# First attention of a four-stage kernel: the query projection in two halves, the routing products later in the order, and the values' copies out of PSUM on VectorE

## The chip, the core and the metric

The kernel runs on one core of a Trainium2 chip. The core has TensorE (PE in the profile; its weight loads are PEld), VectorE (DVE), ScalarE (ACT), GpSimd (POOL) and a queue that only issues transfers (SP). Each engine runs its own list of instructions strictly in order and waits on semaphores that other engines raise. Matrix products land in PSUM, eight banks of 512 fp32 columns; VectorE and ScalarE read them from there. The metric is device microseconds (us) for one execution.

## The reference, cut to what matters

Sixteen sequences of 112 rows of width 256 pass through four stages: attention over a context of 375 rows with 16 heads, a mixture of experts, a second attention, a second mixture of experts. The change touches the first stage alone, and the routing for the second stage that is computed beside it:

```python
x = x + _L0_xattn_ref(_layernorm(x), ctx, ctx, mask, wq, wk, wv, wo)
x = x + _L0_ffn_ref(_layernorm(x), wr, w1, b1, w2, b2)
# _L0_xattn_ref, per sequence (B = 16) and head (H = 16, width 16)
xq, xk, xv = q @ wq, k @ wk, v @ wv
attn = softmax(xq @ xk.T / 4 + mask)
out  = (attn @ xv) @ wo
# start of _L0_ffn_ref: the router
logits = x @ wr.T
vals, idx = top_k(logits, 2)              # two of 8 experts for each row
pos = cumsum(mask_of_idx, axis=0) - 1     # place of each row in its expert's list
```

## The kernel before, in words

Every projection is three products of a high and a low part (`three`, line 323), each part written as fp32r, to keep fp32 accuracy. One sequence is called a batch here, with index b from 0 to 15.

**The main loop.** The loop `batch_order` runs over 256 + 48 steps n = 16 b + h; a step is called "step h of batch b". Every engine walks the same steps, each with its own lag, so that the heads pass through a pipeline:

- TensorE at step n transposes the weights of head n-3 (`head_transposes`, L437) and then computes the scores of head n (`head_scores`, L429). Every fourth step it multiplies four heads with the values (`heads_values`, L449).
- VectorE at step n subtracts the mask from the scores of head n-1 and takes the minimum (`head_min`, L1218).
- ScalarE at step n copies the transposed weights of head n-4 out of PSUM (`head_copy`, L781) and takes the exponential of head n-2 (`head_exp`, L775).

**The work around the heads.** In between, written out by hand at fixed steps, each batch prepares later batches: the values of batch b+1 (`project_v`, steps 4, 6 and 7 on TensorE, three groups of six products; `v_out`, L753, copies each out of PSUM on ScalarE at steps 5, 7 and 8), the keys of batch b+2 (`project_k`, steps 12 and 14; high part on ScalarE, L745, low part on VectorE, `k_lo`, L1210: the first half at step 14, the second at step 0 of the next batch), and in odd batches the queries of a later pair of sequences (`project_q`, step 15: twelve products in one block; `q_hi` on ScalarE at the next step 0, `q_lo` on VectorE at step 1). Step 9 of ScalarE also splits the next context (`context_hi`, L729), whose low part is made on GpSimd (`context_lo`, L1564). The finished batch b-1 is turned (`values_turned`, L1224, step 5), scaled (step 6) and turned back (`values_returned`, L1237, step 7) on VectorE, multiplied with wo on TensorE (`project_out`, L400, step 8) and added to x on VectorE (`x_added`, L1241, step 9).

**Two PSUM banks for all of this.** The heads keep six banks. Everything else (projections, x transposes, router products) shares banks 6 and 7 through `Banks.use`, which hands them out strictly in turn: the k-th user gets bank 6 or 7 by parity, and TensorE waits for the semaphore of whoever empties the user two places earlier. So one more user shifts who waits for whom.

**Routing beside the heads.** The router's logits of batch b-2 are a small product on TensorE at step 1 (`route_logits`, L342). The batches are grouped in chunks of 4, 4, 4, 3 and 1; when the last of a chunk has its logits, two lists of small VectorE steps start (`Route`, lines 964 to 1076), and `advance` runs two of them at the end of each step. One of them needs a product on TensorE, the counts (`route_counts`, L348 to L355, step 11 of batches 5, 9 and 13 for the first three chunks; the last two chunks have fixed late steps that the change leaves alone). A VectorE step that needs the counts is placed only after them.

Of the kernel before, what the change touches and what calls it, by code (L numbers as in the profile page):

```python
# [67 lines left out]
def build_kernel(nc, x, ctx_n, ctx_t, mask, bmask, wq, wk, wv, wo, wrt, w1, b1, w2, b2, gw, v1, v2, v3, const, out):  # L68
    top = ExitStack()
    with top:  # L70
# [223 lines left out]
        def logits_step(b):  # L294

            return divmod(H * (b + 2) + 1 if b < B - 2 else H * (b + 1) + H - 1, H)

# [4 lines left out]
        def counts_due(step, n=0):  # L302

            late = {3: H * B + 7, 4: H * (B + 1) + 8}
            at = {c: late.get(c, H * (b0 + nb + 1) + 11) for c, (b0, nb) in enumerate(CHUNKS0)}
            return next((c for c in at if at[c] + n == H * step[0] + step[1]), None)
# [25 lines left out]
        def full(bk):  # L332
            return mfull[bk - 6]
# [24 lines left out]
        def pe_attention0(e):  # L358
# [6 lines left out]

            def project_q(p):

                bk = pe_bank(e, ("q", p), ql_done, p + 1)
                if p == 0:
                    e.wait_ge(w_lo, 2)  # L370
                e.wait_ge(xl_done, 2 * p + 2)
                xh, xl = (v.rearrange("p k b s -> p k (b s)") for v in (XH[:], XL[:]))
                for g in range(2):
                    m = three(ps[:, bk, g * 2 * S:(g + 1) * 2 * S],
                              [((wqh[:, k, g * 128:(g + 1) * 128], wql[:, k, g * 128:(g + 1) * 128]), (xh[:, k, :], xl[:, k, :]))
                               for k in range(2)], e)
                m.then_inc(full(bk), 1)

# [76 lines left out]
            for b in range(2):  # L455
                project_x(b)
            project_q(0)
            for c in range(3):
# [3 lines left out]
            for b in (2, 3):  # L462
                project_x(b)
            project_q(1)
            for b, h in batch_order():
# [12 lines left out]
                if b % 2 and b + 3 < B:  # L478
                    if h in (9, 10):
                        project_x(b + 3 + h - 9)  # L480
                    if h == 15:
                        project_q(b // 2 + 2)
                if 1 <= b <= B:
# [234 lines left out]
        def act_attention0(e):  # L718
# [15 lines left out]

            def q_hi(p):
                bk = ready(e, ("q", p))
                if p:
                    e.wait_ge(d_qw, 64 * p)
                e.activation(QH, ps[:, bk, 0:4 * S].rearrange("p (g s) -> p g s", g=2), ACT.Copy, scale=-0.25).then_inc(qh_done, 1)

# [5 lines left out]

            def v_out(b, c):
                bk = ready(e, ("v", b, c))
                if b == 0 and c == 0:
                    e.wait_ge(setup, 3)  # L750
                if b >= 2:
                    e.wait_ge(pv_done, 4 * (b - 1))
                e.activation(VV[:, b % 2, c, :, 0:HD], ps[0:KC, bk, 0:D].rearrange("p (h d) -> p h d", d=HD),  # L753
                             ACT.Copy).then_inc(v_done, 1)
# [34 lines left out]
            for b in range(2):  # L789
                x_hi(b)  # L790
            q_hi(0)
            for c in range(3):
                v_out(0, c)
# [5 lines left out]
            q_hi(1)  # L799
            for b, h in batch_order():  # L800
# [3 lines left out]
                if 0 <= n - 2 < N:  # L804
                    head_exp(n - 2)
                if b and b % 2 == 0 and b + 2 < B and h == 0:
                    q_hi(b // 2 + 1)
                if b + 1 < B and h in (5, 7, 8):
                    v_out(b + 1, (5, 7, 8).index(h))
                if b + 2 < B:  # L810
# [363 lines left out]
        def dve_attention0(e):  # L1174
# [25 lines left out]

            def q_lo(p):
                bk = 6 + banks.at["q", p][0]
                e.wait_ge(qh_done, p + 1)
                e.scalar_tensor_tensor(out=QL, in0=ps[:, bk, 0:4 * S].rearrange("p (g s) -> p g s", g=2), scalar=-0.25, in1=QH,
                                       op0=ALU.mult, op1=ALU.subtract).then_inc(ql_done, 1)
# [6 lines left out]
            def head_min(n):  # L1212
                e.wait_ge(qk_done, n + 1)
                if n == 0:
                    e.wait_ge(negm_done, 1)
                if n >= 4:
                    e.wait_ge(exp_done, n - 3)
                e.tensor_tensor_reduce(out=NS[:, n % 4, :], in0=ps[0:S, n % 3, 0:KEYS], in1=negm[:], scale=1.0, scalar=3.0e38,  # L1218
                                       op0=ALU.add, op1=ALU.min, accum_out=MN[:, n % 4:n % 4 + 1]).then_inc(min_done, 1)

            def values_turned(b):
# [36 lines left out]
            for b in range(2):  # L1258
                x_lo(b)
            q_lo(0)  # L1260
            e.memset(ps[:, 5, :], 1.0).then_inc(pvo_done, 1)
# [10 lines left out]
            for b in (2, 3):  # L1272
                x_lo(b)
            q_lo(1)
            routes = []
            for b, h in batch_order():
                n = b * H + h
                if 0 <= n - 1 < N:
                    head_min(n - 1)
                if b and b % 2 == 0 and b + 2 < B and h == 1:  # L1280
                    q_lo(b // 2 + 1)
                if b == 2 and h == 2:
# [440 lines left out]
        def sp_attention0(e):  # L1723
# [301 lines left out]
```

## Time and profile before

| | us |
|---|---|
| median of 3 runs (1050.4 to 1053.37) | 1051.49 |
| the profiled execution | 1052.4 |
| its span in the trace | 1050.6 |

The first attention fills the span from about 33 to 358 us. The page's busy shares over the whole span are PE 88%, DVE 66%, ACT 52%, POOL 44%. A busy share is an average over four stages; in the timelines, the bracket at a row's end says how long the engine was idle before the instruction and whose result ended that idle time. Two rows of one engine may overlap a little, since the next instruction starts while the last one finishes, so the cost of an instruction to its queue is the distance to the next start.

### The profile page before, as it was taken

How to read it: one execution, taken by the hardware profiler on the slowest of the kernel's cores; microseconds unless marked ns; L12 is line 12 of the kernel's file. 1: busy time of each engine (PE TensorE's matmuls, PEld its weight loads, DVE VectorE, ACT ScalarE, POOL GpSimd, SP SyncE). 2: the span in 40 equal slices, each digit the busy share in tenths (PEclk: the TensorE clock that was granted, in tenths of full speed). 3: DMA queues.
4: the chain of work that ended last, by engine and by line, in shares of the span. 5: the costliest groups of instructions: out<-in, count | busy, mean ns of one | idle time of the engine just before them, and what ended most of it. 6: DMA issues, size and time to landing. Idle time of an engine off the chain costs nothing. (4 is left out here: it accounts for less than half of the span.)

```text
span 1050.6 us, 22845 instructions
## 1 busy us (share of the span) xinstructions
PE 923.2 (88%) x7879; PEld 841.5 (80%) x7879; DVE 692.6 (66%) x1947; ACT 543.5 (52%) x1208; POOL 466.5 (44%) x446
## 2 busy tenths in 40 slices
PE   5889999999999749999899939863999999999997
PEld 4678778878887538999899927652999999999987
DVE  6456676675666647777677628775767777787443
ACT  3677888887888635555555415421323433343220
POOL 2022235243413236666566642475255455545514
PEclk8899999999999959999899969975999999999999
DMA  7878787886875166667766576545353345335101
GB/s 191 169 206 190 198 210 199 237 200 178 201 171 145 31 192 192 177 175 189 186 172 175 139 172 196 178 140 183 127 146 96 102 124 119 97 113 131 21 4 23
DMA packets 110037, 160.22 MB, mean 153 GB/s; under 512 B 11600, under 2 KB 98992, under 8 KB 107984
## 3 DMA queue, kind: packets, MB, share of 16 engines
q1 hardware_dynamic: 95968, 140.16, 49.2%
q0 software_dynamic: 13936, 18.33, 8.9%
q8 instruction: 78, 1.28, 0.5%
q14 instruction: 55, 0.45, 0.1%
HBM read 103.45 MB, written 56.96 MB: 153 GB/s over the span
## 5 line engine op out<-in xcount | busy, mean ns | idle before, releaser
L323 PE MATMUL ps<-XGH,WH 128*128 128x280 f32 (+1 forms) x768 | 223.0, 290 | 13.5 <-ACT GT L847 10.0
L323 PE MATMUL ps<-XGL,WH 128*128 128x280 f32 (+1 forms) x768 | 222.1, 289 | 0.0
L323 PE MATMUL ps<-XGH,WL 128*128 128x280 f32 (+1 forms) x768 | 221.7, 289 | 0.0
L1218 DVE CUSTOM_DVE_ANT_0 NS<-ps,negm 112x375 f32<-112x375 f32 x256 | 137.8, 545 | 91.6 <-PE ps L429 90.7
L1606 POOL TENSOR_TENSOR HTL<-GT,HTH 128x280 fp32r<-128x280 f32 x112 | 117.6, 1050 | 173.0 <-DVE HTH L1346 173.0
L323 PEld LDWEIGHTS ps<-XGH,WH 128*128 128x128 f32 x768 | 148.5, 193 | 18.1 <-ACT GT L847 14.2
L775 ACT ACTIVATE PP<-NS,MN 112x375 f32<-112x375 f32 x256 | 156.8, 613 | 4.2 <-DVE MN L1218 3.6
L323 PE MATMUL ps<-WH,HTH 128*128 128x256 f32 (+1 forms) x536 | 152.4, 284 | 1.4 <-DVE YY L1361 1.4
L323 PE MATMUL ps<-WL,HTH 128*128 128x256 f32 (+1 forms) x536 | 150.5, 281 | 0.0
L323 PE MATMUL ps<-WH,HTL 128*128 128x256 f32 (+1 forms) x536 | 149.9, 280 | 0.0
L323 PEld LDWEIGHTS ps<-XGH,WL 128*128 128x128 f32 x768 | 148.6, 193 | 0.0
L323 PEld LDWEIGHTS ps<-XGL,WH 128*128 128x128 f32 x768 | 148.3, 193 | 0.0
L437 PE MATMUL ps<-cst,PP 112*125 112x112 f32 x768 | 135.3, 286 | 11.5 <-ACT PP L775 10.8
L437 PEld LDWEIGHTS ps<-cst,PP 112*125 112x125 f32 x768 | 111.6, 191 | 32.0 <-ACT PP L775 27.5
L1346 DVE CAST HTH<-GT 128x280 fp32r<-128x280 f32 x256 | 118.9, 467 | 18.6 <-ACT GT L847 12.5
L781 ACT ACTIVATE PT<-ps 125x336 f32<-125x336 f32 x256 | 115.7, 452 | 17.5 <-PE ps L437 16.8
L850 ACT ACTIVATE GT<-ps 128x280 f32<-128x280 f32 x128 | 51.9, 405 | 130.2 <-PE ps L323 125.7
L429 PE MATMUL ps<-KST,QST 96*112 96x376 f32 x256 | 104.6, 410 | 4.5 <-DMA KST<-k_scratch 2.9
L323 PEld LDWEIGHTS ps<-WH,HTH 128*128 128x128 f32 (+1 forms) x536 | 99.1, 185 | 2.0 <-DVE YY L1361 1.8
L323 PEld LDWEIGHTS ps<-WL,HTH 128*128 128x128 f32 (+1 forms) x536 | 99.3, 185 | 0.0
L323 PEld LDWEIGHTS ps<-WH,HTL 128*128 128x128 f32 (+1 forms) x536 | 99.2, 185 | 0.0
L1564 POOL TENSOR_TENSOR CL<-CT,CH 128x752 fp32r<-128x752 f32 x14 | 25.0, 1789 | 150.1 <-ACT CH L729 150.1
(214 smaller groups left out, 1871.4 us busy)
## 6 DMA issues: line engine op xcount, KB each, us to landing
WG<-in_v SPq DMA_DIRECT2D x48, 512.0 KB, 3.7
KST<-k_scratch SPq DMA_DIRECT2D x48, 376.0 KB, 5.4
WG<-in_w SPq DMA_DIRECT2D x32, 512.0 KB, 5.0
k_scratch<-KHL SPq DMA_DIRECT2D x64, 188.0 KB
CT<-in_ctx_t SPq DMA_DIRECT2D x32, 375.0 KB, 6.8
xg_scratch<-zero SPq DMA_DIRECT2D x8, 1289.8 KB, 9.6
xg_scratch<-zero SPq DMA_DIRECT2D x16, 586.2 KB, 8.7
XG<-xg_scratch SPq DMA_DIRECT2D x14, 536.0 KB, 3.7
```

What stands on the lines that cost most here:

```text
L323: m = e.matmul(out_ap, l, r, start=n == 0, stop=n == len(steps) - 1)
L429: e.matmul(ps[0:S, n % 3, 0:KP], QST[0:ROWS_KQ, b // 2 % 2, up, j, o:o + S], KST[0:ROWS_KQ, b % 2, j, :], start=True, stop=True).then_inc( ...
L437: t = e.transpose(ps[0:KC, 3 + n % 2, c * S:(c + 1) * S], PP[:, n % 4, c * KC:(c + 1) * KC], ident[0:S, 0:S])
L775: e.activation(PP[:, n % 4, :], NS[:, n % 4, :], ACT.Exp, bias=MN[:, n % 4:n % 4 + 1], scale=-1.0).then_inc(exp_done, 1)
L781: e.activation(PT[:, n % NPT, :], ps[0:KC, 3 + n % 2, 0:3 * S], ACT.Copy).then_inc(cp_done, 1)
L850: e.activation(GT[:, gi % 3, :], ps[:, 2 * gi % 4, 0:HALF], ACT.Silu).then_inc(g_act[1], 1)
L1218: e.tensor_tensor_reduce(out=NS[:, n % 4, :], in0=ps[0:S, n % 3, 0:KEYS], in1=negm[:], scale=1.0, scalar=3.0e38, op0=ALU.add, op1=ALU.min, ...
L1346: e.tensor_copy(HTH[:, f, cols], g).then_inc(hh[layer], 1)
L1564: e.tensor_tensor(CL[:], CT[:, b % 2, :, :], CH[:], ALU.subtract).then_inc(cl_done, 1)
L1606: e.tensor_tensor(HTL[:, f, cols], GT[:, gi % 3, :], HTH[:, f, cols], ALU.subtract).then_inc(hl_pool[layer], 1)
```

## The change

Four edits, all in the first attention.

1. `project_q` makes half of the queries per call (six products into a bank of its own). In the loop the first half stays at step 15 of odd batches, the second moves to step 0 of the next batch, behind `heads_values`. `q_hi` and `q_lo` are called per half, at steps 0 and 1 on ScalarE and steps 1 and 2 on VectorE. There is one more user of the two shared banks per pair of sequences.
2. `logits_step` moves the router's logits from step 1 to step 3 for the first fourteen batches; the lists of VectorE steps start two steps later with them.
3. `counts_due` moves the counts from step 11 to step 14 for the first three chunks.
4. The values' copies of batches 1 to 15 move from ScalarE to VectorE, at the same steps 5, 7 and 8, right behind `head_min`. Those of batch 0 stay on ScalarE.

```diff
-            return divmod(H * (b + 2) + 1 if b < B - 2 else H * (b + 1) + H - 1, H)
+            return divmod(H * (b + 2) + 3 if b < B - 2 else H * (b + 1) + H - 1, H)
...
-            at = {c: late.get(c, H * (b0 + nb + 1) + 11) for c, (b0, nb) in enumerate(CHUNKS0)}
+            at = {c: late.get(c, H * (b0 + nb + 1) + 14) for c, (b0, nb) in enumerate(CHUNKS0)}
...
-                bk = pe_bank(e, ("q", p), ql_done, p + 1)
+                bk = pe_bank(e, ("q", p, g), ql_done, 2 * p + g + 1)
...
-                for g in range(2):
-                    m = three(ps[:, bk, g * 2 * S:(g + 1) * 2 * S],
...
+                three(ps[:, bk, 0:2 * S], [((wqh[:, k, g * 128:(g + 1) * 128], wql[:, k, g * 128:(g + 1) * 128]), (xh[:, k, :], xl[:, k, :]))
...
                     if h == 15:
-                        project_q(b // 2 + 2)
+                        project_q(b // 2 + 2, 0)
+                if b and b % 2 == 0 and b + 2 < B and h == 0:
+                    project_q(b // 2 + 1, 1)
...
-                if b and b % 2 == 0 and b + 2 < B and h == 0:
-                    q_hi(b // 2 + 1)
-                if b + 1 < B and h in (5, 7, 8):
-                    v_out(b + 1, (5, 7, 8).index(h))
+                if b and b % 2 == 0 and b + 2 < B and h in (0, 1):
+                    q_hi(b // 2 + 1, h)
...
+            def v_out(b, c):
+                bk = ready(e, ("v", b, c))
...
+                e.tensor_copy(VV[:, b % 2, c, :, 0:HD], ps[0:KC, bk, 0:D].rearrange("p (h d) -> p h d", d=HD)).then_inc(v_done, 1)
...
                 if 0 <= n - 1 < N:
                     head_min(n - 1)
-                if b and b % 2 == 0 and b + 2 < B and h == 1:
-                    q_lo(b // 2 + 1)
+                if b + 1 < B and h in (5, 7, 8):
+                    v_out(b + 1, (5, 7, 8).index(h))
+                if b and b % 2 == 0 and b + 2 < B and h in (1, 2):
+                    q_lo(b // 2 + 1, h - 1)
...
             def write_q(p):
-                e.wait_ge(ql_done, p + 1)
+                e.wait_ge(ql_done, 2 * p + 2)
```

**TensorE at the end of batch 5**, from the last product of the second half of the keys (step 14) into the query block (step 15). KHL is the keys' high and low parts, XH, XL and w_qh, w_ql those of x and wq, r_m the routing masks; `kl_done` is raised by `k_lo`, `xt2` by ScalarE's copy of a transposed x. Before:

```order
L323 MATMUL ps<-CH,w_kl 128x376
L437 MATMUL ps<-cst,PP 125x112 [waits cp_done,exp_done]
L437 MATMUL ps<-cst,PP 125x112 x2
L429 MATMUL ps<-KST,QST 112x376 [waits min_done]
L323 MATMUL ps<-XH,w_qh 128x224 [waits xl_done,xt2]
L323 MATMUL ps<-XL,w_qh 128x224
L323 MATMUL ps<-XH,w_ql 128x224
```

After the change:

```order
L323 MATMUL ps<-CH,w_kl 128x376
L348 MATMUL ps<-r_m,cst 112x32 [waits r_sel,xt2]
L351 MATMUL ps<-r_m,cst 112x24
L351 MATMUL ps<-r_m,cst 112x16
L351 MATMUL ps<-r_m,cst 112x8
L434 MATMUL ps<-cst,PP 125x112 [waits cp_done,exp_done]
L434 MATMUL ps<-cst,PP 125x112 x2
L426 MATMUL ps<-KST,QST 112x376 [waits min_done]
L323 MATMUL ps<-XH,w_qh 128x224 [waits xl_done,kl_done]
L323 MATMUL ps<-XL,w_qh 128x224
L323 MATMUL ps<-XH,w_ql 128x224
```

The counts now stand between the keys and the queries and take a turn of the two banks, so the query block waits for `kl_done`, the low part of the keys just made, where it waited for `xt2`.

**VectorE at steps 5 and 6 of batch 5.** The two ISA rows are one `head_min`; OT is the turned attention output, OS and ON its scaling; r_sel, r_l, mx and tq belong to the routing lists. Before:

```order
L1218 ISA NS,MN<-ps,negm 112x375 [waits exp_done,qk_done]
L1218 ISA MN 112x1
L1224 STREAM_TRANSPOSE OT<-ps 128x512 [waits pv_done]
L964 TENSOR_TENSOR r_sel<-r_sel,tq 112x32 [waits rv]
L972 SCALAR_TENSOR_TENSOR r_l<-r_sel,lg 112x32 [waits rv]
L1218 ISA NS,MN<-ps,negm 112x375 [waits exp_done,qk_done]
L1218 ISA MN 112x1
L1230 RECIPROCAL OS<-OT 128x16 [waits pvo_done]
L1232 TENSOR_TENSOR ON<-OT,OS 128x2x8x16 [waits rv]
L976 TENSOR_REDUCE mx<-r_l 112x4 [waits rv]
L964 TENSOR_TENSOR r_sel<-r_l,mx 112x32 [waits rv]
```

After the change:

```order
L1218 ISA NS,MN<-ps,negm 112x375 [waits exp_done,qk_done]
L1218 ISA MN 112x1
L1227 COPY VV<-ps 125x16x16 [waits pv_done,mfull0]
L1232 STREAM_TRANSPOSE OT<-ps 128x512 [waits pv_done]
L976 TENSOR_REDUCE mx<-lg 112x4 [waits rv,lg2]
L964 TENSOR_TENSOR r_sel<-lg,mx 112x32 [waits rv]
L1218 ISA NS,MN<-ps,negm 112x375 [waits exp_done,qk_done]
L1218 ISA MN 112x1
L1238 RECIPROCAL OS<-OT 128x16 [waits pvo_done]
L1240 TENSOR_TENSOR ON<-OT,OS 128x2x8x16 [waits rv]
L964 TENSOR_TENSOR r_sel<-r_sel,cst 112x32 [waits rv]
L976 TENSOR_REDUCE tq<-r_sel 112x4 [waits rv]
```

A copy of the values, which waits for a product on TensorE (`mfull0`), stands ahead of the turning of the last batch's output; the routing steps stand two steps later, so that the pair that a step ran at step 3 now runs at step 5.

## Rows read from the trace of the kernel before

**Rows 1.** What TensorE waited for from 74 to 358 us (total, times, longest).

```profile
PE ps L437 <- ACT PP L775: 8.7, 34, 0.4
```

**Rows 2.** Windows: batches 5, 7, 9 and part of 9; busy us, granted clock.

```profile
136.92:159.39 22.47, 20.89 (x227) 18.14 (x226) 17.92 (x74) 18.33 (x46) 7.86 (x10) 1.00 0.91 216
...
178.96:199.98 21.02, 20.12 (x219) 17.36 (x218) 14.29 (x50) 17.90 (x45) 10.23 (x13) 1.00 0.89 236
219.87:244.09 24.22, 22.63 (x229) 19.72 (x228) 17.64 (x75) 18.46 (x46) 7.87 (x10) 0.93 0.76 182
...
235.80:239.30 3.50, 3.50 (x35) 3.24 (x34) 0.91 (x4) 1.29 (x3) 0.00 (x0) 0.58 1.08 336
```

**Rows 3.** ScalarE in batch 6: start, duration, instruction, idle time before it.

```profile
161.06 0.45 ACT L781 ACTIVATE PT<-ps 125x336 f32<-125x336 f32 x1 [0.34 <-PE ps L437]
...
165.36 0.38 ACT L753 ACTIVATE VV<-ps 125x256 f32<-125x256 f32 x1 [0.79 <-PE ps L323]
...
170.82 0.45 ACT L781 ACTIVATE PT<-ps 125x336 f32<-125x336 f32 x1 [0.42 <-PE ps L437]
```

**Rows 4.** Window: values' stretch of batch 6; PE, PEld, DVE, ACT, POOL busy.

```profile
165.36:170.50 5.14, 5.14 (x58) 4.64 (x57) 2.97 (x11) 5.04 (x12) 0.02 (x1) 1.00 0.95 211
```

**Rows 5.** Group of the x split's low part: count, busy us, mean ns, idle before.

```profile
L1198 DVE TENSOR_TENSOR XL<-ps,XH 128x224 fp32r<-128x224 f32 x14 | 5.4, 383 | 0.6 <-ACT XH L733 0.6
```

**Rows 6.** VectorE at the turn to batch 6 and at its step 9.

```profile
158.48 0.54 DVE L1210 TENSOR_TENSOR KHL<-ps,KHL 128x376 fp32r<-128x376 f32 x1
...
170.50 0.42 DVE L1241 TENSOR_TENSOR X<-ps,X 112x256 f32<-112x256 f32 x1 [1.20 <-PE ps L400]
```

**Rows 7.** TensorE: first query product, transposes behind the block, product with wo.

```profile
157.81 0.27 PE L323 MATMUL ps<-XH,w_qh 128*128 128x224 f32 x1
...
159.14 0.48 PE L437 MATMUL ps<-cst,PP 112*125 112x112 f32 x3
...
169.35 1.12 PE L400 MATMUL ps<-wos,OR 128*112 128x256 f32 x4
```

**Rows 8.** VectorE in batch 5, from step 5 to step 10.

```profile
142.44 0.71 DVE L1224 STREAM_TRANSPOSE OT<-ps 128x512 f32<-128x512 f32 x1
...
143.38 0.55 DVE L1218 CUSTOM_DVE_ANT_0 NS<-ps,negm 112x375 f32<-112x375 f32 x1
...
146.76 0.55 DVE L1218 CUSTOM_DVE_ANT_0 NS<-ps,negm 112x375 f32<-112x375 f32 x1
...
148.03 0.42 DVE L1241 TENSOR_TENSOR X<-ps,X 112x256 f32<-112x256 f32 x1 [0.71 <-PE ps L400]
...
149.15 0.67 DVE L1061 TENSOR_TENSOR gate<-mx 112x4 f32<-112x4 f32 x1
149.74 0.53 DVE L1218 CUSTOM_DVE_ANT_0 NS<-ps,negm 112x375 f32<-112x375 f32 x1
```

**Rows 9.** ScalarE in batch 5: first values' copy, context's split, exponential of head 9.

```profile
142.89 0.38 ACT L753 ACTIVATE VV<-ps 125x256 f32<-125x256 f32 x1 [0.53 <-PE ps L323]
...
147.06 0.86 ACT L729 ACTIVATE CH<-CT 128x752 fp32r<-128x752 f32 x1
...
150.32 0.61 ACT L775 ACTIVATE PP<-NS,MN 112x375 f32<-112x375 f32 x1 [0.44 <-DVE MN L1218]
```

**Rows 10.** GpSimd in batch 5: the context's low part.

```profile
148.01 1.79 POOL L1564 TENSOR_TENSOR CL<-CT,CH 128x752 fp32r<-128x752 f32 x1 [3.60 <-ACT CH L729]
```

**Rows 11.** TensorE in batch 5: the counts, and the transposes of head 9.

```profile
151.11 0.38 PE L348 MATMUL ps<-r_m,cst 112*112 112x32 f32 x2 [1.01 <-DVE XL L1198]
...
151.92 0.56 PE L437 MATMUL ps<-cst,PP 112*125 112x112 f32 x3
```

**Rows 12.** TensorE in batch 13: the counts, and the transposes of head 9.

```profile
317.29 0.29 PE L348 MATMUL ps<-r_m,cst 112*112 112x32 f32 x2
...
318.32 0.58 PE L437 MATMUL ps<-cst,PP 112*125 112x112 f32 x3
```

**Rows 13.** VectorE in batch 13: the addition to x.

```profile
315.38 0.42 DVE L1241 TENSOR_TENSOR X<-ps,X 112x256 f32<-112x256 f32 x1 [0.71 <-PE ps L400]
```

More of the change, by code:

```diff
@@ L364, in project_x, with project_q @@
                 pe_x_transposes(e, XN[:, b, :], bk).then_inc(full(bk), 1)
-            def project_q(p):
-                bk = pe_bank(e, ("q", p), ql_done, p + 1)
+            def project_q(p, g):
+                bk = pe_bank(e, ("q", p, g), ql_done, 2 * p + g + 1)
                 if p == 0:
@@ L372, in project_q @@
                 xh, xl = (v.rearrange("p k b s -> p k (b s)") for v in (XH[:], XL[:]))
-                for g in range(2):
-                    m = three(ps[:, bk, g * 2 * S:(g + 1) * 2 * S],
-                              [((wqh[:, k, g * 128:(g + 1) * 128], wql[:, k, g * 128:(g + 1) * 128]), (xh[:, k, :], xl[:, k, :]))
-                               for k in range(2)], e)
-                m.then_inc(full(bk), 1)
+                three(ps[:, bk, 0:2 * S], [((wqh[:, k, g * 128:(g + 1) * 128], wql[:, k, g * 128:(g + 1) * 128]), (xh[:, k, :], xl[:, k, :]))
+                                           for k in range(2)], e).then_inc(full(bk), 1)
             def project_k(b, g):
@@ L456, in pe_attention0 @@
                 project_x(b)
-            project_q(0)
+            for g in range(2):
+                project_q(0, g)
             for c in range(3):
@@ L463, in pe_attention0 @@
                 project_x(b)
-            project_q(1)
+            for g in range(2):
+                project_q(1, g)
             for b, h in batch_order():
@@ L733, in x_hi, with q_hi @@
                 e.activation(XH[:, :, b % 2, :], ps[:, bk, 0:2 * S].rearrange("p (k s) -> p k s", k=2), ACT.Copy).then_inc(xh_done, 1)
-            def q_hi(p):
-                bk = ready(e, ("q", p))
+            def q_hi(p, g):
+                bk = ready(e, ("q", p, g))
                 if p:
                     e.wait_ge(d_qw, 64 * p)
-                e.activation(QH, ps[:, bk, 0:4 * S].rearrange("p (g s) -> p g s", g=2), ACT.Copy, scale=-0.25).then_inc(qh_done, 1)
+                e.activation(QH[:, g, :], ps[:, bk, 0:2 * S], ACT.Copy, scale=-0.25).then_inc(qh_done, 1)
             def k_hi(b, g):
@@ L745, in k_hi, with v_out @@
                 e.activation(KH[:, g, :], ps[:, bk, 0:KP], ACT.Copy).then_inc(kh_done, 1)
-            def v_out(b, c):
-                bk = ready(e, ("v", b, c))
-                if b == 0 and c == 0:
+            def v_out(c):
+                bk = ready(e, ("v", 0, c))
+                if c == 0:
                     e.wait_ge(setup, 3)
-                if b >= 2:
-                    e.wait_ge(pv_done, 4 * (b - 1))
-                e.activation(VV[:, b % 2, c, :, 0:HD], ps[0:KC, bk, 0:D].rearrange("p (h d) -> p h d", d=HD),
+                e.activation(VV[:, 0, c, :, 0:HD], ps[0:KC, bk, 0:D].rearrange("p (h d) -> p h d", d=HD),
                              ACT.Copy).then_inc(v_done, 1)
@@ L790, in act_attention0 @@
                 x_hi(b)
-            q_hi(0)
+            for g in range(2):
+                q_hi(0, g)
             for c in range(3):
-                v_out(0, c)
+                v_out(c)
             context_hi(1)
@@ L798, in act_attention0 @@
                 x_hi(b)
-            q_hi(1)
+            for g in range(2):
+                q_hi(1, g)
             for b, h in batch_order():
@@ L1199, in x_lo, with q_lo @@
                                 ALU.subtract).then_inc(xl_done, 1)
[L1201 to L1204, printed above, removed]
+            def q_lo(p, g):
+                bk = 6 + banks.at["q", p, g][0]
+                e.wait_ge(qh_done, 2 * p + g + 1)
+                e.scalar_tensor_tensor(out=QL[:, g, :], in0=ps[:, bk, 0:2 * S], scalar=-0.25, in1=QH[:, g, :],
                                        op0=ALU.mult, op1=ALU.subtract).then_inc(ql_done, 1)
@@ L1219, in head_min @@
                                        op0=ALU.add, op1=ALU.min, accum_out=MN[:, n % 4:n % 4 + 1]).then_inc(min_done, 1)
+            def v_out(b, c):
+                bk = ready(e, ("v", b, c))
+                if b == 1 and c == 0:
+                    e.wait_ge(setup, 3)
+                if b >= 2:
+                    e.wait_ge(pv_done, 4 * (b - 1))
+                e.tensor_copy(VV[:, b % 2, c, :, 0:HD], ps[0:KC, bk, 0:D].rearrange("p (h d) -> p h d", d=HD)).then_inc(v_done, 1)
             def values_turned(b):
@@ L1259, in dve_attention0 @@
                 x_lo(b)
-            q_lo(0)
+            for g in range(2):
+                q_lo(0, g)
             e.memset(ps[:, 5, :], 1.0).then_inc(pvo_done, 1)
@@ L1273, in dve_attention0 @@
                 x_lo(b)
-            q_lo(1)
+            for g in range(2):
+                q_lo(1, g)
             routes = []
```

## The prediction, made before the change was run

> **What bounds the kernel now.** I read the waits of TensorE first, then windows cut at the first score product of each batch, then the timelines of batches 5, 6 and 13 engine by engine. In the list of waits the reader is to see how little TensorE waits: in 284 us of the main loop its largest wait, for ScalarE's exponentials, sums to 8.7 us in 34 pieces of at most 0.4 [rows 1]. The loop is a relay: TensorE's own instructions fill the steps with projections, and only at steps 2, 3, 10 and 11, where no projection is due, does ScalarE's chain of copy and exponential set the pace. The windows show which batches are long. Batch 7, an odd one, takes 21.02 us; batch 5, with the counts of a chunk, 22.47; batch 9, also with counts, 24.22, and there the granted clock is 0.93 [rows 2]. So 1.45 us of batch 5 belong to the counts: TensorE stands 1.01 us before them, because the bank is freed by the x split on VectorE, and resumes 0.81 after their start [rows 11].
>
> **Own time.** The profiled execution took 1052.4 us, 1.8 more than its span; the median of the runs is 1051.49, so 0.9 is taken off the sum at the end. A measurement of this kernel can tell about 0.3%, 3.2 us, from no change.
>
> **The values' copies: what ScalarE gives back.** 45 copies of 0.38 us leave ScalarE. The first of a batch finds ScalarE waiting 0.79 for TensorE, and after all three and the context's split it waits again, 0.42, for the transposes behind the product with wo [rows 3]. Between them TensorE is busy 5.14 of 5.14 us [rows 4]. The work taken away lies beside TensorE's: 0 us for the end. Were it on the path, it would be up to 45 x 0.3 = 13.5 us (a copy costs its queue some 0.08 less than it lasts, as below).
>
> **What VectorE takes.** The trace has no such copy. Nearest are two VectorE reads of PSUM: 224 columns in 0.383 us [rows 5], 376 in 0.54 [rows 6]. By the line through them 256 columns take 0.416. An instruction starts some 0.08 before the last ends (149.74 against 149.15 + 0.67 [rows 8]), so a copy costs its queue 0.34; the bounds are 0.30 and 0.46, and I take 0.34, as 256 lies near 224. In the same way a minimum costs 0.47, the transpose of the output 0.64, and a pair of routing steps 0.31 (143.38 less 142.44 + 0.64 [rows 8]).
>
> In ordinary batches (12 of the 15) this fits. The first copy waits for TensorE's product and starts where ScalarE's does, at 165.36 [rows 3]; the transpose of the last batch's output now stands behind it. From there to the addition to x at 170.50 [rows 6] VectorE is busy 2.97 of 5.14 us [rows 4]; with 0.64 and 3 x 0.34 it is 4.6, leaving 0.5. At the upper price, 5.0, it still fits. The turned-back output, with two minima and a copy behind it in that queue (2 x 0.47 + 0.34), is then ready near 168.7, before TensorE wants it at 169.35 [rows 7]. So 0 us. If the cover were gone, each 0.1 us more per batch would be 1.2 in all.
>
> In batches 5, 9 and 13 it doesn't fit, because the routing lists share these steps. Today VectorE runs in batch 5 without a pause from 142.44 to the end of the fifth minimum at 146.76 + 0.47 = 147.23, and then waits 0.71 for the addition at 148.03 [rows 8]. The order after the change has the same amount of work in that stretch (four pairs of routing steps again, the lists' first ones, since they start two steps later) and three copies. It begins when the values are there, at 142.89 [rows 9]: 142.89 + 4.79 + 1.02 = 148.70, so the addition is 0.67 late. Three more things follow.
> - The exponential of head 7 comes after the fourth minimum, which ends 0.34 + 0.31 + 0.47 (copy, pair, last minimum) earlier, at 147.58; the exponential takes its queue about 0.5 (0.61 long [rows 9]), so the context's split starts at 148.1 in place of 147.06, and GpSimd's low part runs 149.05 to 150.84 in place of 148.01 to 149.80 [rows 9, 10].
> - Behind the addition and its statistics, which take 1.12 (148.03 to 149.15 [rows 8]), VectorE comes to the next routing step at 149.82. That step has two inputs in SBUF. Today the step in that place took 0.67 and ended at 149.82, just behind GpSimd's 149.80 [rows 8, 10]. I take it that it is held until 150.85 again. With the second step of the pair the minimum of head 9 starts at 151.05, not 149.74: 1.3 late.
> - The exponential behind it moves from 150.32 [rows 9] to 151.63 and ends at 152.24; the transposes of head 9 start at 152.28, against 151.92 today behind the counts [rows 11]. Thus batch 5 is 0.36 late there, although the counts are gone from that place.
>
> Batch 13 runs 167.35 us behind batch 5 (the additions, 315.38 and 148.03 [rows 8, 13]), so its transposes come at 319.63 against 318.32 [rows 12]: 1.31. Batch 9 I take like batch 5. If the routing step weren't held, a pair would cost 0.31, the transposes would start 0.9 earlier, and the three terms would be -0.54, -0.54 and 0.41.
>
> The Trainium skill, SBUF — State Buffer, section Who interferes with whom, says that a VectorE instruction with two SBUF inputs contends with a GpSimd instruction that reads SBUF, and that the later one blocks fully. The trace agrees (0.67 us, ended with GpSimd's); by that rule the held sum stands, 7.3 us, without it 4.6.
>
> **The counts at step 14.** They cost TensorE 1.03 us in batch 13, with nothing to wait for [rows 12], and 0.81 in batch 5. There the keys' second half stands before them and no slack behind: 0.81, 1.03, 1.03.
>
> **The bank that comes with them.** In batches 5 and 9 the counts take a turn between the keys' second half and the queries, so the query block waits for the keys' low part on VectorE. That part stands behind the minimum of head 15, whose scores TensorE issues just before the queries. Both move together, so their distance can be read from today's rows: queries at 157.81 [rows 7], low part done at 158.48 + 0.54 = 159.02 [rows 6], a wait of 1.21 twice. What queues behind it on TensorE is the next transposes, which ScalarE waits for.
>
> **The query in halves.** Twelve products take 1.33 us (157.81 to 159.14 [rows 7]) before and after; six move behind one set of transposes, a score and the values. The chain that ScalarE then sets begins with the copy at 161.06, for which it waits 0.34 [rows 3]; the transposes that it waits for come behind all twelve products either way. So 0, six times; bounds are a gain of 0.66 each (4.0), if the chain could start after the first half, and nothing lost. For the transposes before that copy (0.48 long [rows 7]) must start near 160.5, so what stands between the two sets takes 160.5 - 159.14 = 1.4, and the second half starts near 157.81 + 0.66 + 1.4 = 159.9, when its bank has been free since 159.02. Two reads of 224 columns in place of one of 448 add 0.1 us or so to two queues that wait there.
>
> **The logits at step 3.** They fill a wait of up to 0.4 for an exponential [rows 1] in place of another such wait: 0. Bounds: 0.1 gained per batch, or 0.38 lost, the length of two small products [rows 11], if the wait were gone.
>
> **Sum.** Batch 5: 0.36 + 0.81 + 1.21 = 2.4; batch 9: 0.36 + 1.03 + 1.21 = 2.6; batch 13: 1.31 + 1.03 = 2.3; together 7.3. 1052.4 + 7.3 - 0.9 = 1058.8. I leave the clock as it is: in batch 9 TensorE runs 3.5 us at a granted clock of 0.58 [rows 2], most of it at 1.2 GHz, the lower of its two levels, which costs about 3.5 x 0.42 = 1.5 us; the new waits could bring this to batch 5, or a shift could spare it in batch 9.
>
> **Rivals.**
> - The routing step isn't held by GpSimd: 4.6 us, 1056.1. For it: the split of the context may move less than I think.
> - No measurable change. VectorE's slack absorbs the copies also in the three batches. Then batch 5 loses today's 1.45 [rows 2] and gets 0.81 + 1.21: 0.6; batch 9 0.8, batch 13 0.4 at most: 1.8, or 1053.3. Against it: VectorE's pause there is 0.71 now [rows 8], and the copies need 1.02 plus a later start of 0.45.
> - Faster. ScalarE and not TensorE ends the stretch of the values: it is busy 5.04 of 5.14 there [rows 4]. Then up to 0.3 us per copy come off the path; 13.5 - 7.3 = 6.2 faster, 1045.3. It decides from 0.23 us per copy on (7.3 + 3.2 over 45). Against it stands the wait of 0.42 at 170.82 [rows 3].
> - Slower still. The copy on VectorE lasts so long that ordinary batches lose too: beyond 0.5 us of queue the slack is gone; at 0.6 each of 12 batches loses 0.3: 3.6 more, 1062.4. Against it: both neighbours [rows 5, 6].
>
> **How the numbers follow.** Forecast (held) 0.42, not held 0.18, no change 0.22, faster 0.10, slower still 0.08. So slower by over 0.3% (above 1054.6) is 0.68, within it 0.22, faster 0.10. The predicted time is 1058.8. The range leaves out the faster case, most of the slower-still one and what little of the no-change case lies below its middle: 1052 to 1061.5, which also takes in the clock's 1.5 us on either side of the first three.
>
> **What would show it.** Ordinary odd batches keep 21.0 us. In batch 5 the first row of the values' copies on VectorE starts near 142.9 and lasts 0.42; the addition to x waits for no product of TensorE; the routing step behind it is long and ends with GpSimd's; the transposes of head 9 wait about 1.6 us for an exponential. The first query product of batches 5 and 9 shows a wait of about 1.2 for KHL, where batches 7 and 11 show none. The prediction is wrong if ordinary batches change by more than 0.2, if the copies last under 0.3 or over 0.5, or if the clock falls in other batches.

## The result, and the profile after

The changed kernel takes 1063.87 us (median of 8 runs, 1061.24 to 1071.42); the kernel before, run beside it, 1053.06 (10 runs). The ratio is 1.0108, 95% interval 1.0077 to 1.0139: slower. The profiled execution took 1065.43 us with a span of 1063.5. The forecast of 1058.8, with a range up to 1061.5, had the direction and the places right, and the amount too small.

What TensorE waited for in the main loop, 74 to 370 us (total, times, longest), beside [rows 1]:

```profile
PE ps L434 <- ACT PP L775: 17.1, 41, 1.7
PE ps L323 <- DVE KHL L1210: 6.7, 13, 1.1
```

The wait for ScalarE's exponentials has doubled, and its longest piece went from 0.4 to 1.7 us. Windows of batches 5, 7, 9 and 13 of the changed kernel, each from its first score product to the next batch's, and of 3 us in batch 5 (busy us of PE, PEld, DVE, ACT, POOL; granted clock; DMA share; GB/s), beside [rows 2]:

```profile
137.02:162.94 25.92, 22.14 (x222) 18.85 (x220) 18.66 (x71) 17.67 (x43) 7.82 (x10) 0.93 0.81 194
183.18:203.55 20.37, 19.39 (x213) 16.72 (x212) 14.79 (x53) 17.21 (x41) 10.25 (x13) 1.00 0.86 235
224.12:251.51 27.39, 23.67 (x224) 19.92 (x222) 18.62 (x72) 17.78 (x43) 7.82 (x10) 0.88 0.63 153
312.33:337.33 25.00, 22.26 (x214) 19.21 (x212) 16.30 (x62) 16.62 (x39) 3.79 (x4) 0.86 0.55 130
153.50:156.50 3.00, 3.00 (x25) 2.67 (x16) 0.73 (x3) 0.92 (x3) 0.00 (x0) 0.50 1.13 283
```

Batch 7 is 0.65 shorter than before, and the even batch 6 is 0.67 longer (20.24 against 19.57): a pair of ordinary batches takes 40.6 us before and after, so all that the halves of the query did there was to move work over the boundary. The loss lies in batches 5, 9 and 13 (22.47, 24.22 and 20.23 before). The last row is the reading that matters most: the granted clock is 0.50, TensorE's lower level of 1.2 GHz, for 3 us in a batch where it was 1.00 throughout before.

VectorE in batch 5 of the changed kernel (start, duration, instruction, idle time before it): the first copy of the values, the addition to x, the routing step behind it, the minimum of head 9, beside [rows 8]:

```profile
142.98 0.42 DVE L1227 COPY VV<-ps 125x256 f32<-125x256 f32 x1 [1.00 <-PE ps L323]
...
148.77 0.42 DVE L1249 TENSOR_TENSOR X<-ps,X 112x256 f32<-112x256 f32 x1
...
149.78 1.21 DVE L964 TENSOR_TENSOR r_sel<-r_sel,cst 112x32 f32<-112x32 f32 x1
...
151.14 0.55 DVE L1218 CUSTOM_DVE_ANT_0 NS<-ps,negm 112x375 f32<-112x375 f32 x1
```

ScalarE there (exponential of head 7, the context's split, exponential of head 9) and GpSimd's low part, beside [rows 9, 10]:

```profile
147.74 0.61 ACT L775 ACTIVATE PP<-NS,MN 112x375 f32<-112x375 f32 x1 [0.53 <-DVE MN L1218]
148.26 0.81 ACT L730 ACTIVATE CH<-CT 128x752 fp32r<-128x752 f32 x1
...
151.73 0.61 ACT L775 ACTIVATE PP<-NS,MN 112x375 f32<-112x375 f32 x1 [1.24 <-DVE MN L1218]
```

```profile
149.16 1.78 POOL L1576 TENSOR_TENSOR CL<-CT,CH 128x752 fp32r<-128x752 f32 x1 [4.69 <-ACT CH L730]
```

And TensorE: the transposes of head 9, a product of the keys behind them, the counts, the first query product, beside [rows 7, 11]:

```profile
152.39 0.58 PE L434 MATMUL ps<-cst,PP 112*125 112x112 f32 x3 [1.68 <-ACT PP L775]
...
154.84 0.52 PE L323 MATMUL ps<-CH,w_kl 128*128 128x376 f32 x1
...
159.36 0.29 PE L348 MATMUL ps<-r_m,cst 112*112 112x32 f32 x2
...
161.92 0.37 PE L323 MATMUL ps<-XH,w_qh 128*128 128x224 f32 x1 [1.11 <-DVE KHL L1210]
```

Read as a chain: VectorE no longer waits ahead of the addition; the step behind it takes 1.21 us and ends at 150.99, just behind GpSimd's 150.94; the minimum, the exponential and the transposes are late in turn; TensorE stands 1.68 us; and then its products of 376 columns take 0.52 us each, where most take 0.34 at the full clock.

### The profile page after: what moved, and what is told of

It is laid out like the page before. It is cut to its first block, busy times and chain, and to the rows that moved or that the text cites. A ratio compares the mean times of both kernels' runs of the same rounds, so it can differ in the third digit from the quotient of the medians.

```text
span 1063.5 us, 22877 instructions
## 1 busy us (share of the span) xinstructions
PE 928.3 (87%) x7879; PEld 847.6 (80%) x7879; DVE 707.4 (67%) x2000; ACT 535.9 (50%) x1171; POOL 465.5 (44%) x446
## 4 chain that ended last, share of the span: by engine, by line
PE 41%; DVE 4%; issue 3%; DMA 1%; POOL 1%; ACT 1%; POOLq 0%; DVEq 0%; ACTq 0%; SPq 0%
PE ps L323 33%; PE ps L603 2%; PE ps L620 1%; DVE HTH L1358 1%; PE ps L515 1%; PE ps L671 1%; POOL xg_scratch L1566 1%; PE ps L337 1%; DMA x_scratch<-GT,XG 1%; DMA X<-x_scratch 0%; PE ps L611 0%; PE ps L688 0%; ACT XT L892 0%; DMA XG<-xg_scratch 0%; DVE r_sel L964 0%
## 5 line engine op out<-in xcount | busy, mean ns | idle before, releaser
L1358 DVE CAST HTH<-GT 128x280 fp32r<-128x280 f32 x256 | 119.2, 469 | 18.7 <-ACT GT L847 12.7
L1566 POOL DMA_INDIRECT xg_scratch<-XN,dest x64 | 62.3, 973 | 75.9 <-issue 57.1
```

Of the source, the lines that this page charges most:

```text
L1358: e.tensor_copy(HTH[:, f, cols], g).then_inc(hh[layer], 1)
L1566: e.indirect_dma_start(out=dst.ap()[0:bound, :], out_offset=bass.IndirectOffsetOnAxis(ap=dest[:, d, b:b + 1], axis=0), in_=XN[:, b, 0:RW], ...
```

## The experiments

**How they are read.** The start of the loop varies between executions: batch 3 began between 93.6 and 100.7 us in the profiles of this study, since TensorE waits up to 3.7 us for the transfer of KST ahead of batch 2, and its clock in that batch varies (1.00 with the copies alone, 0.74 with both edits). What follows the last score takes 690.4 to 698.2 us. So kernels are compared batch by batch and by the time from the first score of batch 3 to the last of batch 15 ("the loop"): 261.62 us before, 274.35 after, 12.7 longer. Batch lengths and the loop are those of one profile each, and the falls of the clock that it happens to hold, counted in the table, are part of them. The ratio compares medians of several runs. Batch lengths in us:

| kernel | 5 | 9 | 13 | loop, less before | falls of the clock | ratio to before, interval |
|---|---|---|---|---|---|---|
| before | 22.47 | 24.22 | 20.23 | 0 | 1 | |
| changed | 25.92 | 27.39 | 25.00 | +12.7 | 3 | 1.0108 (1.0077 to 1.0139) |
| changed, again | 25.93 | 25.08 | 24.03 | +10.8 | 3 | 1.0098 (1.0076 to 1.0120) |
| copies alone | 25.07 | 26.66 | 23.75 | +8.6 | 3 | 1.0050 (1.0026 to 1.0074) |
| changed, copies back | 23.34 | 24.45 | 23.02 | +5.8 | 2 | 1.0023 (0.9998 to 1.0049) |
| order alone | 24.01 | 24.21 | 21.50 | +2.7 | 0 | 1.0038 (1.0012 to 1.0064) |
| changed, nothing at step 9 | 23.05 | 23.60 | 21.22 | +2.3 | 0 | 1.0017 (0.9996 to 1.0038) |
| copies alone, nothing at step 9 | 23.07 | 24.81 | 20.60 | +1.6 | 1 | 1.0003 (0.9981 to 1.0024) |
| changed, wait filled | 24.38 | 25.30 | 22.55 | +7.8 | 1 | 1.0059 (1.0036 to 1.0082) |
| changed, both edits | 20.91 | 21.21 | 20.23 | -1.1 | 0 | 0.9980 (0.9961 to 1.0000) |
| before, both edits | 21.04 | 21.04 | 19.59 | -4.3 | 0 | 0.9943 (0.9921 to 0.9965) |

**Theory 1:** in batches 5, 9 and 13 VectorE is late, its routing step at step 9 is held until GpSimd's subtraction ends, TensorE stands, and its clock falls. **Rival A:** the copies on VectorE cost by themselves, in all batches. **Rival B:** the counts at step 14 and their turn of the banks are the loss.

**Copies alone.** The kernel before, with `v_out` moved as in the change and nothing else.

> The kernel before with the values' copies on VectorE at steps 5, 7 and 8, and nothing else of the change. Theory 1 (VectorE late at step 9 of batches 5, 9 and 13, a routing step held there by GpSimd's subtraction, TensorE still for 1.7 us and then on the lower clock): with the lists still begun at step 3, what VectorE issues at step 9 of these batches is a step on the gates, not the long one, so the loss is small, 0 to 3 us over the kernel before (1052 to 1056 us), and TensorE's longest wait for PP at batch 5 stays under 1.3 us. Rival A (the copies themselves cost, in all batches): nearly the whole loss, 9 to 12 us (1061 to 1065 us), with ordinary batches longer than 40.6 us a pair.

Measured: 1059.94 us, 5.3 over the kernel before; that is more than theory 1 had it and less than rival A. Ordinary pairs stay at 40.6, so rival A is out. In batch 5, on VectorE and on GpSimd; on TensorE, which now stands ahead of the counts; and the window behind that (columns as above, the clock 0.50):

```profile
147.13 1.08 DVE L1059 TENSOR_TENSOR gate<-mx 112x4 f32<-112x4 f32 x1
```

```profile
146.41 1.78 POOL L1572 TENSOR_TENSOR CL<-CT,CH 128x752 fp32r<-128x752 f32 x1 [4.71 <-ACT CH L729]
```

```profile
149.50 0.38 PE L348 MATMUL ps<-r_m,cst 112*112 112x32 f32 x2 [1.53 <-DVE XL L1196]
```

```profile
150.40:153.40 3.00, 3.00 (x31) 2.35 (x31) 1.30 (x6) 1.04 (x3) 0.00 (x0) 0.50 1.13 288
```

The expectation that the step on the gates would be cheap was wrong: four columns are held 1.08 us, until GpSimd ends at 148.19. It matters when the step is issued and when GpSimd ends, not how large the step is. Theory 1 stands with this correction: the copies alone bring the held step and the fall in all three batches, whichever routing step falls on step 9 (in batches 9 and 13 it is held until 233.75 and 320.55, and GpSimd ends at 233.73 and 320.52). In batch 13 the clock fell though no wait of TensorE in that batch was longer than 0.80 us.

**Copies back.** The changed kernel with the copies on ScalarE again.

> The changed kernel with the values' copies back on ScalarE: the query in halves, logits and counts late stay. Theory 1: VectorE comes to step 9 of batches 5, 9 and 13 some 0.3 to 0.7 us earlier, so the held step still costs, but less; the bank turn of the counts stays (1.1 us in batches 5 and 9): 1055 to 1060 us. Rival A (the copies cost by themselves): 1052 to 1054 us. Rival B (counts at step 14 and their bank turn are the loss): 1062 to 1065 us, as the changed kernel.

**Order alone.** The kernel before with the two numbers of the order changed.

```diff
-            return divmod(H * (b + 2) + 1 if b < B - 2 ...
+            return divmod(H * (b + 2) + 3 if b < B - 2 ...
...
-            at = {c: late.get(c, H * (b0 + nb + 1) + 11) ...
+            at = {c: late.get(c, H * (b0 + nb + 1) + 14) ...
```

> The kernel before with the logits at step 3 and the counts at step 14 only: query whole, copies on ScalarE. Theory 1: as the changed kernel with the copies back, 1055 to 1060 us, since the halves of the query cost nothing: the two within 1.5 us of each other. Rival B: 1062 to 1065 us. Rival A: 1052 to 1053 us. If the halves of the query cost, this one is faster than the one with the copies back by more than 2 us.

Measured: 1057.69 and 1058.83, both inside theory 1's range and far from rival B's. The two differ by the halves of the query alone. In batch 5, where neither loses its clock, both stand 3.0 us above their ordinary batch 11 (23.34 less 20.35, 24.01 less 21.03): the halves cost nothing. The loop with the copies back is longer by falls of the clock in batches 9 and 13, at waits of 1.11 and 1.15 us that are the same in the other run, where no fall follows.

**Nothing at step 9.** The changed kernel, with VectorE's routing steps left out of step 9 and taken later.

```diff
-                advance(routes, 2 if n < N else 0 ...
+                advance(routes, (0 if h == 9 else 2) if n < N else 0 ...
```

> The changed kernel with no routing step issued on VectorE at step 9 of any batch (two steps later in the list, so the selection is done at step 11 and the counts still have it at step 14). Theory 1: no routing step lies under GpSimd's subtraction, TensorE's waits for PP of 1.68 us in batches 5, 9 and 13 fall under 0.7 us, its granted clock stays at 1.00 from 153 to 157 us, and 6 to 9 us are back: 1055 to 1058 us; the wait of the query for the counts' bank (1.1 us) stays. Rival B (the counts at step 14 and their bank turn): 1062 to 1065 us, and the clock still falls behind the bank wait. Rival A: 1062 to 1064 us.

Measured: 1056.54. TensorE's waits for the exponentials, and batches 5 and 9:

```profile
PE ps L434 <- ACT PP L775: 13.0, 41, 0.8
```

```profile
138.20:161.25 23.05, 20.59 (x221) 17.47 (x220) 18.36 (x71) 17.68 (x43) 7.83 (x10) 1.00 0.90 220
222.40:246.00 23.60, 21.08 (x223) 17.69 (x222) 18.35 (x72) 17.71 (x43) 7.84 (x10) 1.00 0.80 191
```

The clock is 1.00 in both, and the three batches give back 2.9, 3.8 and 3.8 us: 10.4 of the 12.7 in the loop, above the 6 to 9 expected, of which 6.5 are the clock (below). Rival B, that the counts are the loss, is out as the main cause; what they do cost is measured below. The expectation was wrong that no routing step would lie under GpSimd's subtraction. One still did, a step later; VectorE's step, and TensorE's transposes of head 9 in batch 5:

```profile
151.47 0.72 DVE L964 TENSOR_TENSOR r_sel<-r_sel,cst 112x32 f32<-112x32 f32 x1
```

```profile
151.15 0.58 PE L434 MATMUL ps<-cst,PP 112*125 112x112 f32 x3 [0.30 <-ACT PP L775]
```

It was held until 152.19, with GpSimd's subtraction ending at 152.13. But it stands behind the minimum of head 9 there and not ahead of it, and the wait of 1.68 us became 0.30. So what costs is a held step ahead of a minimum that TensorE needs soon.

**The same, on the kernel with the copies alone.**

> The kernel before with the values' copies on VectorE and no routing step at step 9. Theory 1 (the copies cost nothing but the later hold and its clock): batches 5, 9 and 13, which stand 4.1, 5.6 and 4.2 us above ordinary ones with the copies alone, come to within 1.5 us of ordinary; time 1048 to 1051 us, not slower than the kernel before. Rival (VectorE's added 1.26 us a batch costs in these batches without the hold too): 1054 us or more.

Measured: 1056.14, above the expected 1048 to 1051 and by the number alone in the rival's range; but the kernel before took 1054.70 beside it, and the ratio is 1.0003: no slower than before. The loop is 1.6 above it and 7.0 below the copies with their held step. So the copies cost mainly through that step. "Within 1.5 us of ordinary" held in batch 13 alone (1.0). Batch 5 keeps 2.0, with the counts at step 11, and batch 9 keeps 3.8, since a wait of 1.07 us there is followed by a fall of the clock.

**Is it the clock?** The changed kernel, with products that nothing needs put where TensorE would stand; the hold and the lateness stay.

```diff
+                if n in (5 * H + 9, 9 * H + 9, 13 * H + 9):
+                    e.wait_ge(cp_done, n - 1)
+                    for _ in range(8):
+                        e.matmul(ps[0:S, 3 + n % 2, 3 * S:4 * S], ident[0:S, 0:S], ident[0:S, 0:S], start=True, stop=True)
                 e.wait_ge(exp_done, n + 1)
```

> The changed kernel, with eight matrix products of the identity with itself (into columns of PSUM that nothing reads) put on TensorE just ahead of the transposes that wait 1.68 us in batches 5, 9 and 13. The held step, the lateness of VectorE and the counts' place stay. Theory of the clock (the fall is what the prediction left out; TensorE's own standstill brings it): the wait shrinks to some 0.3 us, the granted clock stays 1.00 behind it, and intervals 12 of these batches go from 3.85, 4.38 and 4.37 us to about 2.5 us each: 4 to 5.5 us less than the changed kernel, a span of 1058 to 1060 us. Rival (the clock falls for something else in these batches, or its fall costs nothing since other engines set the pace there): the clock still falls or the batches stay as long; no less than 1062 us.

Measured: 1062.82 us, span 1061.4. TensorE in batch 5 (the trace has two records for each of the eight products), and the windows of batches 5, 9 and 13:

```profile
151.80 1.82 PE L433 MATMUL ps<-cst 112*112 112x112 f32 x16
153.65 0.58 PE L438 MATMUL ps<-cst,PP 112*125 112x112 f32 x3
```

```profile
138.27:162.65 24.38, 22.25 (x237) 19.11 (x236) 18.65 (x71) 17.55 (x43) 7.83 (x10) 1.00 0.87 209
223.82:249.12 25.30, 23.11 (x239) 19.71 (x238) 18.62 (x72) 17.83 (x43) 7.82 (x10) 0.98 0.73 177
311.11:333.66 22.55, 20.96 (x229) 18.28 (x228) 16.12 (x62) 16.29 (x39) 3.79 (x4) 1.00 0.62 142
```

The transposes come no earlier: from score 11 to score 12 it takes 2.44 us in batch 5, with the filling and without. But the next interval goes from 3.85, 4.38 and 4.37 us in the three batches to 2.42, 2.43 and 2.44. That is 5.3 us, given back by useless work on TensorE alone, so the fall of the clock is what they were. The span came out above the expected 1058 to 1060: the clock now falls at the end of batch 9, behind the bank's wait of 1.11 us (0.4 us there and 1.2 in batch 10), the loop began 1.3 us later than in the first profile of the changed kernel, and what follows it took 1.6 longer. By the time alone the rival's "no less than 1062" was met; its condition, that the clock still falls there or the batches stay as long, was not. The changed kernel took 1066.52 beside this run, 3.7 more.

**A standstill made elsewhere.** To the changed kernel with both edits (below), fills of an unused buffer are added on VectorE in ordinary batches, first at step 10, then at step 9.

```diff
+                if h == 10:
+                    for _ in range({3: 3, 4: 5, 6: 3, 7: 5, 8: 5, 10: 3, 11: 5, 12: 3}.get(b, 0)):
+                        e.wait_ge(rv, Chain.n)
+                        dve_step(e.memset(R2["w"][:], 0.0))
```

> The run with both edits, and fills of an unused buffer on VectorE at step 10 of eight ordinary batches: three in batches 3, 6, 10 and 12, five in batches 4, 7, 8 and 11, so that TensorE waits for PP some 1 us or some 1.6 us there with no routing, no counts and no bank turn near. Theory 1 (a long standstill of TensorE itself is what its clock falls behind): after all four longer ones the granted clock is 0.50 for 3 us or more and the batch is longer than ordinary by the fills and 1.3 to 1.6 us more; after the shorter ones in none or some. Rival (the clock falls for what else happens in batches 5, 9 and 13): the granted clock stays 1.00 in all eight, and each is longer by its fills alone.

Measured: no answer, as no standstill came about. Batch 7, on VectorE and on TensorE:

```profile
194.76 1.84 DVE L1328 MEMSET r_w<- 112x256 f32 x5
```

```profile
195.56 0.58 PE L434 MATMUL ps<-cst,PP 112*125 112x112 f32 x3 [0.33 <-ACT PP L775]
```

VectorE is 1.84 us late and the batch only 0.4 longer: the minimum that is delayed is wanted behind the keys' products of step 12, which cover it.

> The run with both edits and fills of an unused buffer on VectorE at step 9, not 10, of eight ordinary batches: one fill (0.37 us) in 10 and 12, two in 3 and 6, three in 8 and 11, four in 4 and 7. A fill at step 10 lay under the keys' products of step 12; one at step 9 delays the minima that TensorE needs ahead of them. Theory: TensorE's wait for PP in the batch is 0.4 us plus the fills, up to 1.9 us with four; behind waits over 1.5 us the clock is at 0.50 for 3 us or more, behind 1.0 to 1.2 us sometimes, under 0.9 us not, and each fall adds 1.3 to 1.6 us to the batch. Rival (the fall belongs to the routing batches): clock 1.00 throughout.

Measured in batch 4, four fills at step 9: VectorE, TensorE, and windows of the batch and of 3 us behind the wait; the last row is batch 8, with three fills:

```profile
130.44 1.45 DVE L1328 MEMSET r_w<- 112x256 f32 x4
```

```profile
132.99 0.58 PE L434 MATMUL ps<-cst,PP 112*125 112x112 f32 x3 [1.59 <-ACT PP L775]
```

```profile
117.56:140.71 23.15, 20.40 (x209) 17.65 (x208) 13.63 (x49) 16.20 (x39) 3.81 (x4) 0.93 0.75 177
...
133.99:136.99 3.00, 3.00 (x27) 2.67 (x20) 0.35 (x2) 0.62 (x2) 0.00 (x0) 0.50 0.53 145
...
205.71:227.24 21.53, 19.13 (x209) 16.28 (x208) 14.84 (x49) 16.89 (x40) 3.81 (x4) 1.00 0.78 199
```

Batch 4 has no routing, counts or bank turn, and does what batch 5 of the changed kernel does: a wait of 1.59, then the clock at 0.50, and 2.9 us more in all (23.15 against 20.24): 1.4 by lateness and 1.55 in the next interval. Batch 7 does the same at 1.58 (2.65 us more). Batches 8 and 11, with waits of 1.20, keep the clock and lose 0.9 to 1.0. The rival that the fall belongs to the routing batches is out.

**The changed kernel again.**

> The changed kernel itself once more, beside the run with the filled wait. Both theories: 1060 to 1066 us, the waits of 1.68 us in batches 5, 9 and 13 and the clock at 0.50 behind each, as in its first profile; a batch without the fall would show that chance has a part in it.

Measured: 1066.52. Batch 9, transposes of head 9 and the window behind them:

```profile
240.04 0.58 PE L434 MATMUL ps<-cst,PP 112*125 112x112 f32 x3 [1.68 <-ACT PP L775]
```

```profile
240.04:244.04 4.00, 3.87 (x44) 3.25 (x44) 2.83 (x14) 3.17 (x9) 0.75 (x1) 1.00 0.97 242
```

The same wait of 1.68, and here the clock stays at 1.00 (it fell later, behind the bank's wait of that batch). So a wait of this length doesn't decide by itself. That bears on the filled wait: a fall can be missing by chance. But of ten unfilled waits of 1.5 to 1.7 us from batch 3 on, in all profiles, this is the only one without the lower clock, so that three filled ones in a row escaped by chance is unlikely.

**The counts, and a faster version.** Nothing at step 9, and the counts at step 2 of the next batch, where the turn of the banks makes nobody wait: first on the changed kernel, then on the kernel before.

```diff
-            at = {c: late.get(c, H * (b0 + nb + 1) + 14) ...
+            at = {c: late.get(c, H * (b0 + nb + 1) + 18) ...
```

> The changed kernel with no routing step on VectorE at step 9 and with the counts four steps later again, at step 2 of batches 6, 10 and 14, where the two banks are free. Theory 1 (hold, clock, and the counts' bank turn and missing cover): against the run without step 9 alone (span 1053.6) the batch-end wait of 1.11 us goes in batches 5 and 9 (2.7 us with its neighbours) and the uncovered counts of step 14 (0.8 us in each of three batches) go, at most 0.7 us each coming back at the new place: span 1048 to 1051, time 1050 to 1053 us. Rival (all that is left beside the hold is spread over the batches by the copies): span still 1053.

Measured: 1053.4. Batches 5, 9 and 13 lose another 2.1, 2.4 and 1.0 us and are within 0.9 of ordinary, and the counts cost 0.6 to 0.9 at their new place; 3.4 us net in the loop. The span was 1055.3, outside the expected 1048 to 1051: against the run without step 9 alone batch 3 began 3.1 us later in this execution, and what follows the loop took 2.0 longer.

> The kernel before with these two edits alone (no routing step at step 9, counts at step 2 of batches 6, 10 and 14). Theory 1: its own batches 5, 9 and 13 stood 1.45, 3.19 and 0.66 us above ordinary ones, by the same hold (0.67 us in batch 5) and the same fall of the clock in batch 9; they become ordinary but for up to 0.7 us of counts each: span 1045.3 to 1047.5, time 1047 to 1050 us, faster than both kernels. Rival: the hold is a feature of the change alone, and the kernel before gains nothing: 1051 to 1053 us.

Measured: 1049.81 us, ratio 0.9943 (0.9921 to 0.9965), faster than both kernels, with a span of 1047.9, 0.4 above the expected range. TensorE's waits for the exponentials, and batches 5, 9 and 13:

```profile
PE ps L437 <- ACT PP L775: 8.4, 29, 0.4
```

```profile
137.83:158.87 21.04, 20.15 (x220) 17.39 (x218) 15.92 (x64) 18.01 (x45) 7.86 (x10) 1.00 0.93 216
...
219.51:240.55 21.04, 20.15 (x219) 17.39 (x218) 15.81 (x65) 18.02 (x45) 7.86 (x10) 1.00 0.81 186
301.09:320.68 19.59, 18.43 (x203) 15.62 (x202) 13.84 (x57) 16.67 (x41) 3.80 (x4) 1.00 0.73 169
```

All three are ordinary now, at the full clock; the counts cost 0.2 to 0.4 in batches 6, 10 and 14.

## Why the prediction missed: the clock

**What held.** The chain up to TensorE's wait came step by step, in batch 5 to 0.15 us: copies of 0.416 us (measured 0.420, the mean of 45); the addition at 148.70 (148.77); GpSimd's end at 150.84 (150.94); the held step's end at 150.85 (150.99); the minimum at 151.05 (151.14); the transposes at 152.28 (152.39); the bank's wait 1.21 (1.11). The terms set at 0 for ordinary batches, the query in halves and the logits were 0, though the sign that ordinary odd batches keep 21.0 us was wrong: they take 20.37, as six products now lie in the next batch. As the Trainium skill has it (SBUF — State Buffer, Who interferes with whom), a VectorE step with two inputs in SBUF fully waits for a GpSimd reader that came first; the run with the copies alone agrees to the point that a step of four columns took 1.08 us.

**What failed.** The step "I leave the clock as it is", a term of 0, with a remark that the new waits could bring the fall to batch 5 and 1.5 us for it in the range. The prediction had the new wait itself (it said about 1.6 us, 1.68 was measured) and set no term for what the clock does behind it. Yet the clock fell in all three batches, and "the clock falls in other batches", one of the prediction's own signs of being wrong, came true in 5 and 13. From the profiles of before and of the filled wait, each with its one fall (1.54 us in both: intervals 12 and 13 of batch 9 before, the end of batch 9 and the start of batch 10 filled) taken off, and with the 0.66 that moves into the next batch counted in, the change without the clock costs 2.6, 2.9 and 2.3 us in batches 5, 9 and 13: 7.8, where the sum said 2.4, 2.6 and 2.3: 7.3. Most of that half microsecond is the bank's turn: from score 15 to the next batch's first it takes 2.53 us in batches 5 and 9 and 1.16 in batch 7, 1.37 more, where the forecast was 1.21. The remaining 4.9 of the 12.7 are the clock: 1.54, 2.47 and 2.45 us in the changed kernel's three batches, 6.46 in all, less the 1.54 that the kernel before had. Added to the forecast it would have been 1063.7, beside the measured 1063.87. That it fits so well is in part luck: the two medians are 10.8 apart and not 12.2, the forecast started from 1051.5 where the kernel before had 1053.06 in this comparison, and in the second profile of the changed kernel the clock leaves 3.0 and not 4.9. The rivals "isn't held", "no change" and "faster" are refuted; "slower still" had a time nearer to the result, by a mechanism that didn't happen (ordinary batches don't lose).

**What the sum didn't show.** It gave the copies and the order one joint price. The runs part them. By the ratios the copies alone cost 0.50%, 5.3 us, and the order alone 0.38%, 4.0; that is 9.3 together, near the change's own 10.8, and which of the two is dearer isn't shown. In the loop it is 8.6 and 2.7 us, but the profile of the copies holds three falls of the clock and that of the order none. The copies cost by the step at 9: the ratio is 1.0050 with it and 1.0003 without.

**What stays open.** Why one wait of 1.68 us is followed by the fall and the next is not, and why the clock fell behind 0.80 us in batch 13 of the copies alone. No run here separates the wait from what TensorE did before it.

## What to carry to other kernels

Where TensorE sets the pace, a new wait has two prices: its length, and what TensorE's clock costs behind it; here waits of 1.68 us drew falls of the clock that cost 1.5 to 2.5 us a batch. So when a chain of delays is worked out, ask at its end how long TensorE stands, and count the fall wherever the trace of before shows one behind a shorter wait. And a small VectorE step with two SBUF inputs is only small where GpSimd isn't reading: moving one by a single step of the order gave back 10.4 of the 12.7 us, the clock's share included, although it was held there too: the minimum behind it is wanted only after the keys' products.

## What the runs showed of the hardware that was not expected

- The clock follows a standstill of TensorE often, not always. From batch 3 on, in all profiles, of ten waits between 1.5 and 1.7 us, seven were followed by a fall from 1.00 to 0.50, in two the clock was at 0.50 by the wait's end, and one was followed by none; of two dozen between 1.0 and 1.2 us, five were followed by a fall and one had it by its end; and in batch 13 of the copies alone it fell though no wait of that batch was longer than 0.80.
- A VectorE step held by GpSimd ends with GpSimd's instruction whatever its own size: steps of 4 and of 32 columns ended within 0.05 us of it (149.82 and 149.80 before, 150.99 and 150.94 after, 148.21 and 148.19 with the copies alone). Fills, which have no input, were not held: the four of the row above took 0.27 us each, though the first two ran beside the same subtraction.
